# Light and heavy attention heads moved from the per-head path to the duo path

### What is the reference?

```python
def coor_descent(s, k):                      # 50 dependent steps over 1024 scores
    ...
light_out = light_local_attn(x, ...)         # 8 heads of 64, windows of 128 tokens
scores_q, idx_q = route(x, q_routing_token, 128)     # coor_descent and top_k
scores_kv, idx_kv = route(x, kv_routing_token, 256)
routed_q, routed_kv = x[idx_q], x[idx_kv]
attn = softmax(q @ k.T)                      # 8 heads of 64, 128 queries x 256 keys
routed_out = heavy_attn(routed_q, routed_kv, ...) * scores_q
return light_out + scatter(routed_out at idx_q)
```

### Which lines change?

Light and heavy attention become shapes of the duo class, without the split of queries and keys into two halves of f16 (`halves` is False: their products stay f32). One list of duos and one ring of three double banks run from the light stage to the latent one. Each light or heavy duo takes one window of 12 places in `order`, with its scores in one window, its dots in the next, and its sums and its division in the one after. The waits of the border before the light stage are cut, and the border before the causal stage is gone; one empty window is left before causal. The tail of cross-attention, the descent, the picks and the ends of the heavy heads are put at places among the windows, and ScalarE copies the picked rows out of the bank. The per-head functions (scores, maximum, exp, reciprocal, normalise, turn, weigh) are gone.

```diff
-class Attention:
...
+    def __init__(self, name, heads, nq, halves, score_packs, peaks, dot_packs):
+        self.name, self.H, self.nq, self.halves = name, heads, nq, halves
...
+    own = [(t, t * P, t * P, (t + 1) * P) for t in range(T)]
+    yield Wide("light", H8, T, False, [own], [[(0, 0, T, 0, P)]], [own])
+    yield Wide("heavy", H8, 1, False, [[(0, 0, 0, NKV)]], [[(0, 0, 1, 0, NKV)]], [[(0, 0, 0, NQ), (1, P, 0, NQ)]])
+    yield Wide("causal", H16, T, True, [[(0, 0, 0, P), (1, P, 0, 2 * P)], [(2, 0, 0, 3 * P)], [(3, 0, 0, S)]],
                [[(0, 0, 1, 0, P), (0, 1, 1, P, 2 * P)], [(0, 2, 1, 0, 3 * P)], [(0, 3, 1, 0, S)]],
...
+        def dense(st, n):
+
+            return part(arena, 6144 * (n % 2), [2, 3072]) if st is latent else part(arena, 4096 + 2560 * (n % 2), [2, 1280])
+
+        def total(st, n):
+            return part(arena, (12288 if st is latent else 9216) + 1024 * (n % 2), [2, S])
+
+        def o_store(st, j, p):
+            return {"light": o_light[j], "heavy": ho[j]}.get(st.name, o_wide)[:, p, :]
...
-        for g in range(len(all_heads) + 3):
-            scored_now = all_heads[g] if g < len(all_heads) else None
-            turned = all_heads[g - 1] if 1 <= g <= len(all_heads) else None
-            summed = all_heads[g - 2] if 2 <= g < len(all_heads) + 2 else None
-            if summed and summed[1] % summed[0].G != summed[0].G - 1:
...
-                if t == 0 and turned:
-                    order.append(("reciprocal", *turned, turned[0].nq - 1))
...
+        duos = [(st, j, p) for st in (light, heavy, causal, latent) for j in range(J) for p in range(st.H // 2)]
+        first_duo = {(st.name, j): n for n, (st, j, p) in enumerate(duos) if p == 0}
...
+        def opened(n):
+
+            return n + (n >= first_duo["causal", 0])
...
+            if n + 1 < len(duos):
+                after = duos[n + 1][0]
+                across_put(w, 3.0 if after in (light, heavy) else 20.2 if st is heavy else 5.2, "duo project", after, n + 1, 0)
+                if after is latent:
+                    across_put(w, 7.1, "duo project", latent, n + 1, 1)
+            if st in (light, heavy):
+                across_put(w, 0.0, "duo score", st, n, 0)
+                across_put(w, 0.1, "duo peaks", st, n)
+                across_put(w + 1, -0.1, "duo crest", st, n)
+                across_put(w + 1, 6.0, "duo dots", st, n, 0)
+                across_put(w + 2, 1.0, "duo sum", st, n, 0)
+                across_put(w + 2, 1.1, "take duo", st, n)
+                across_put(w + 2, 3.5, "den", st, n)
+                across_put(w + 2, 3.6, "settle", st, n)
+                continue
...
+        for at, *what in ((0.3, "untangle", cross, len(quads) - 1), (2.5, "turn out", cross, J - 1), (5.0, "end", cross, J - 1),
+                          (9.5, "end2", cross, J - 1), (12.2, "norm", light, J - 1), (12.3, "features", light, J - 1),
+                          (16.0, "norm2", light, J - 1), (17.0, "route", light, J - 1), (20.0, "descent", light, 0),
+                          (21.0, "normal", light, J - 1), (26.0, "duo value", light, J - 1, 0, 0), (32.0, "duo value", light, J - 1, 0, 1)):
+            across_put(0, at, *what)
+        for k in range(CD_STEPS - 1):
+            across_put(0, 20.5 + 0.95 * k, "descend", light, 1)
+        picks_at = 20.5 + 0.95 * CD_STEPS
+        across_put(0, picks_at, "descended", light, 0)
+        across_put(0, picks_at + 0.3, "columns", light, 0)
+        for j in range(J):
+            for r in range(2):
+                for t in range(T):
+                    across_put(0, picks_at + 1.5 + 8 * j + 4 * r + t, "pick", light, j, r, t)
+            across_put(0, picks_at + 10.6 + 8 * j, "gather", heavy, j, 0)
+            across_put(0, picks_at + 10.7 + 8 * j, "gather", heavy, j, 1)
+            across_put(0, picks_at + 11.6 + 8 * j, "duo value", heavy, j, 0, 0)
+            w = first_duo["heavy", j] + (6 if j == 0 else 6)
+            at = (4.0, 7.0, 13.0, 17.0) if j == 0 else (0.0, 6.0, 12.0, 16.0)
+            for a, what in zip(at, ("end0", "end a", "end b", "end2")):
+                across_put(w, a, what, heavy, j)
+        w = first_duo["causal", 0]
+        across_put(w, -4.5, "norm", causal, 0)
+        across_put(w, 1.0, "norm2", causal, 0)
+        across_put(w, 3.0, "normal", causal, 0)
+        across_put(w, 9.0, "duo value", causal, 0, 0, 0)
+        across_put(w, 9.1, "duo value", causal, 0, 0, 1)
...
-        order.append(("border across", causal))
...
+        for what, *k in order[order.index(("border", light)):]:
...
                     def border():
                         pe.wait_ge(quad_peaked, peaks_total)
                         pe.wait_ge(dots_exp, dots_total)
-                        pe.wait_ge(sums_taken, len(quads) // 2)
-                        pe.wait_ge(misc.free, misc.filled)
+                        pe.wait_ge(frames_made, 5)
+                        pe.wait_ge(borders_made, 1)

...
-                        mm = pe.matmul(s[:, 0:w], q[:, t * P:(t + 1) * P], keys[:, k0:k0 + w], start=True, stop=True)
-                        mm.then_inc(scores_ready.sem, 1)
...
-                    def turn(st, u, m):
-
...
+                        q, keys = q_source(st, j), k_sources(st, j)[0][1]
+                        pe.matmul(banks[0][:, 0:st.nq * P], q_weight(st, p), q, start=True, stop=True)
+                        pe.matmul(banks[1][:, 0:keys.shape[-1]], k_weight(st, p), keys, start=True, stop=True).then_inc(duo_projected if st.halves else keep_filled, 1)
...
+                    def product(out_, h, st, n, kind, tile, other, start):
+
+                        own = slice(64 * h, 64 * h + 64)
+                        if not st.halves:
+                            q, keys = q_whole[own, n % 3, :], k_whole[own, n % 3, :]
+                            a, b = (q, keys) if kind == "score" else (keys, q)
+                            yield pe.matmul(out_, a[:, tile], b[:, other], start=start, stop=True, skip_group_check=True)
+                            return
+                        for x_, y_ in HALVES:
+                            q, keys = q_duo[own, n % 3, :, :], k_duo[own, n % 3, :, :]
+                            a, b = (q, keys) if kind == "score" else (keys, q)
+                            yield pe.matmul(out_, a[:, x_, tile], b[:, y_, other], start=start and (x_, y_) == (0, 0), stop=True, skip_group_check=True)

...
+                            for mm in zip(*(product(banks[h][:, c0:c0 + k1 - k0], h, st, n, "score", slice(t * P, (t + 1) * P), slice(k0, k1), e == 0) for h in range(2))):
+                                mm = mm[1]
...
+                        terms = []
+                        if st in (light, heavy):
+                            terms = [(dense(st, n), 128 * k, 128 * k + st.nq * P, 0) for k in range(1 if st is light else 2)]
...
+                        for e, (src, c0, c1, q0) in enumerate(terms):
+                            for h in range(2):
+                                mm = pe.matmul(bk[64 * h:64 * h + 64, q0:q0 + c1 - c0], ones_f[:, 0:64], src[:, h, c0:c1], start=(e == 0), stop=True, skip_group_check=True)
...
                    def duo_project(st, n, piece):
+                        if not st.halves:
+                            at = slot2("duo project", st, n, piece)
+                            n_q, n_k = st.nq * P, k_sources(st, duos[n][1])[0][1].shape[-1]
+                            act.activation(q_whole[:, n % 3, 0:n_q], bank[at][:, 0:n_q], ACT.Copy, scale=Q_SCALE[st.name])
+                            act.activation(k_whole[:, n % 3, 0:n_k], bank[at + 1][:, 0:n_k], ACT.Copy).then_inc(kept, 1)
...
+                    def pick(j, r, t):
+
+                        if t:
+                            return
+                        bk = drain(misc, ("pick", j, r))
+                        if j:
+                            act.wait_ge(hot_ready, r + 1)
+                        act.activation(picked[r], bk[:, :], ACT.Copy).then_inc(misc.free, 1)
...
-                        dve.reciprocal(share[n % 2], bk[:, :]).then_inc(misc.free, 1)
+                        w = st.nq * P
+                        dve.reciprocal(share(st, n)[:, 0:w], bk[:, 0:w]).then_inc(misc.free, 1)
...
+                        st, j, p = duos[n]
+                        w = st.nq * P
...
+                        o = o_store(st, j, p)[:, 0:w]
+                        pool.tensor_tensor(o, o, share(st, n)[:, 0:w], ALU.mult).then_inc(duo_settled, 1)
...
-                    def normalise(st, u, t):
-                        pr = probs_of(st, ug, st.tile(t))
-                        pool.tensor_scalar(pr, pr, rden[:, ug % 2, t:t + 1], 1.0, ALU.mult, ALU.mult).then_inc(probs_ready.sem, 1)
```

More of the change, by code:

```diff
@@ L147, in decoder @@
         self_, cross = narrow_shapes()
-        light, heavy = shapes()
-        causal, latent = wide_shapes()
+        light, heavy, causal, latent = wide_shapes()
```

(108 more changed lines are left out.)

493 lines of the change are left out of this document (119 added, 374 removed).

### Where does the old version spend its time?

One profiled execution on the slowest core, in us unless ns is written; L12 is line 12 of the kernel. 1 busy time (PEld: TensorE's weight loads), 2 busy tenths in 40 slices (PEclk: granted clock), 3 DMA queues, 4 the chain that ended last, 5 costly groups with the idle time before them and its releaser, 6 DMA issues. The chain is left out here.

```text
span 2303.9 us, 32872 instructions
## 1 busy us (share of the span) xinstructions
PE 1997.6 (87%) x12772; PEld 849.2 (37%) x12772; DVE 1406.1 (61%) x2801; ACT 885.9 (38%) x1492; POOL 806.8 (35%) x842
## 2 busy tenths in 40 slices
PE   7998767799898999898969877678999989989798
PEld 2223345444332333224623324454433323323255
DVE  5545594476776666654446547745676776766444
ACT  2544444243433443342225544342433334434321
POOL 2321231143344554661013203212333455635600
PEclk6869879899999999998979998799999999999899
DMA  3000000100001000000030000001000010000000
GB/s 109 1 1 1 1 1 1 44 1 1 1 1 55 1 1 1 1 1 0 5 115 1 1 1 1 1 1 44 1 1 1 1 55 1 1 1 1 1 1 10
DMA packets 24399, 27.02 MB, mean 12 GB/s; under 512 B 2885, under 2 KB 20398, under 8 KB 23726
## 3 DMA queue, kind: packets, MB, share of 16 engines
q1 hardware_dynamic: 24238, 24.83, 3.5%
HBM read 23.77 MB, written 1.05 MB: 11 GB/s over the span
## 5 line engine op out<-in xcount | busy, mean ns | idle before, releaser
L1871 DVE TENSOR_REDUCE peaks<-psum 128x2 f32<-128x1024 f32 (+3 forms) x320 | 308.0, 972 | 233.4 <-PE psum L1304 151.4
L1529 ACT ACTIVATE arena<-psum 128x1024 f32<-128x1024 f32 (+2 forms) x288 | 280.9, 975 | 290.9 <-PE psum L1334 290.9
L1353 PE MATMUL psum<-arena,v_arena 128*64 128x512 f32 (+4 forms) x1280 | 303.0, 561 | 0.4
L1886 DVE RECIPROCAL hx<-psum 128x512 f32<-128x512 f32 x64 | 214.9, 3358 | 104.8 <-PE psum L1367 104.8
L1329 PE MATMUL psum<-qk 64*128 64x512 f16 (+4 forms) x1920 | 235.5, 352 | 30.4 <-DVE qk L1863 10.4
L2192 POOL TENSOR_TENSOR arena<-arena 128x1024 f32<-128x1024 f32 x96 | 225.6, 2350 | 69.2 <-ACT arena L1529 65.2
L2201 POOL TENSOR_TENSOR o_arena<-o_arena,hx 128x512 f32<-128x512 f32 x64 | 81.1, 1267 | 473.6 <-DVE hx L1886 473.6
L1818 DVE TENSOR_REDUCE peaks<-psum 128x4 f32<-128x616 f32 (+2 forms) x160 | 150.4, 947 | 121.2 <-PE psum L982 56.0
L1304 PE MATMUL psum<-qk 64*128 64x512 f16 (+4 forms) x2304 | 213.5, 306 | 10.8 <-DVE qk L1863 7.9
L2166 POOL TENSOR_SCALAR arena<-arena,rden 128x128 f32<-128x128 f32 (+1 forms) x160 | 84.0, 526 | 307.7 <-DVE rden L1912 307.5
L2140 POOL TENSOR_TENSOR rstd<-ve,neg_half 128x4 f32<-128x4 f32 x40 | 40.6, 1016 | 384.9 <-DVE ve L1729 378.1
(11 more groups left out here) (301 smaller groups left out, 3492.8 us busy)
## 6 DMA issues: line engine op xcount, KB each, us to landing
w_b<-in_w_e SPq DMA_DIRECT2D x4, 1024.0 KB, 7.0
w_b<-in_w_qkv SPq DMA_DIRECT2D x2, 1536.0 KB, 9.6
w_a<-in_w_kv SPq DMA_DIRECT2D x2, 1024.0 KB, 5.7
x_t<-in_x_t SPq DMA_DIRECT2D x4, 256.0 KB, 3.0
x<-in_x SPq DMA_DIRECT2D x4, 256.0 KB
w_a<-in_w_kvl SPq DMA_DIRECT2D x2, 512.0 KB, 4.7
w_b<-in_w_o SPq DMA_DIRECT2D x2, 512.0 KB, 10.5
w_a<-in_w_ql SPq DMA_DIRECT2D x2, 512.0 KB, 3.5
```

Of the source, the lines that this page charges most:

```text
L1353: mm = pe.matmul(sums_bank[64 * h:64 * h + 64, q0:q1], v_wide[0:rows_, k, P * p + 64 * h:P * p + 64 * h + 64], dense[n % 2][0:rows_, h, at ...
L1529: act.activation(dense[n % 2][0:rows_, :, c0:c1], psum[0:rows_, at:at + 2, 0:c1 - c0], ACT.Exp).then_inc(duo_exp, 1)
L1871: ins = dve.tensor_reduce(dst, src, AXX, ALU.max, negate=True)
L1886: dve.reciprocal(share[n % 2], bk[:, :]).then_inc(misc.free, 1)
```

### How long did it take before?

| What | Value |
|---|---|
| Time, median of 3 | 2298.23 us |
| Profiled execution, its own time / span of its trace | 2305.46 us / 2303.9 us |
| TensorE busy (share of the span) | 1997.6 us (87%) |
| VectorE busy | 1406.1 us (61%) |
| ScalarE busy | 885.9 us (38%) |
| GpSimd busy | 806.8 us (35%) |
| Light and heavy stage of the first pass, in the timeline | 241 to 432 us |
| First causal duo projected: ScalarE's first copy after it, and its idle time before | at 442.23 us, 11.90 us |
| Exponentials of neighbouring heavy heads, undisturbed (ScalarE at 382.09, 384.12, 386.16 us) | 2.03 us apart |

### What happened to the run time?

The edit cost 1.3% of the run time.

The changed kernel takes 2338.20 us (median of 4 runs, 2334.48 to 2345.57) against 2305.54 us for the kernel before (median of 4): a ratio of 1.0133, with a 95% interval of 1.0082 to 1.0183. It is slower by 32.7 us, where I had forecast 2266 us.

A forecast was written before the change was run, and what follows sets the result against it. No one engine was taken to bound the whole stage: VectorE bounds the descent, latency the heads and norms behind it. Terms -25 + 8 + 5 were given as -12 to -20 us a pass; -16, twice, gave 2266 us, range 2225 to 2303.

The forecast's parts named there:

- The light half: Light attention, bound by VectorE: 28 us and eight copies (about 5 us) leave, 44 us come; net plus 5 us a pass.
- the 49 descent steps: Descent in the light half: its 49 steps on VectorE stay as they were.
- My 0.9 us for the peaks of a duo: Light half on VectorE: peaks estimated at about 0.9 us for each of eight duos.
- The transition: From heavy heads into causal: overlapped ends let causal begin 30 us earlier; net minus 22 us a pass, the larger part.
- a gap of some 20 us at TensorE before causal: Before causal in the kernel before: TensorE taken to have a gap of some 20 us.
- the 3.5 us I had guessed: Heavy half: a duo takes 3.5 us against 2 x 2.03 us for a pair of heads; 3 us less over eight.
- The work moved into causal: Causal windows, where TensorE is full: about 8 us of its work lands there each pass.
- -25 + 8 + 5: Sum of terms over the light and heavy stage into causal: given as -12 to -20 us a pass, taken as -16.
- The way to the other side: Reciprocals lengthen light half 15 us a pass, causal begins no earlier, about 2325 us; slower by over 1% given 0.12.

### Why was the prediction wrong?

**The main cause** is VectorE's wide reciprocal in the light half, which cost what the new structure gained there. The old path took one reciprocal of 128x1 (0.154 us) per tile, the duo path takes one of 128x512 (3.36 us) per duo, eight in each pass. With these cut to 8 columns and all else kept, the kernel took 2291.81 us instead of 2338.20: it was faster than the kernel before by 0.8% (ratio 0.9921), and the passes lost 26.2 and 23.0 us for 8 x 3.36 = 26.9 us removed (2.7 us of the 26.2 lie ahead of the first such reciprocal). The reverse agrees: eight such reciprocals added to the kernel before made its passes 24.1 and 26.8 us longer (ratio 1.0287).

A second cost is as large as the loss itself and stays when the reciprocals are cut: causal attention, from its first projection to its sixteenth and last division, takes 17.5 us more a pass. Counted from the last maxima of cross-attention, a fixed point ahead of the light stage, the changed kernel reaches causal only 0.6 and 4.4 us earlier than the kernel before; with the reciprocals cut it is 26.5 and 27.0 us. So the reciprocals took the gain that was to pay for the work moved into causal.

**The light half: right engine, wrong size.** I had said that VectorE bounds the descent, that it would lose about 33 us of work a pass and gain 44, and that 5 us would remain after stalls. The descent alone, from its first step to its last, went from 45.8 to 60.1 us. Two errors made the term small. First, I balanced VectorE's work over the light half, but its share within the descent decides: four reciprocals, 13.4 us, came into a stretch in which VectorE was busy 44.92 of 46.60 us, and cutting them shortened it by 12.4 us. Second, I took the rest of the half to have slack. It has little, since TensorE waits for the reciprocal to free the bank that the next duo's crest (the row maxima that are subtracted in the dots) needs: with the reciprocals cut, the way from the last pick to the first causal projection shrank from 74.8 to 66.1 us. I had also let the 49 descent steps stay as they were, and they grew by 3.6 us: the one that ran beside GpSimd's multiplication of a settled duo took 1.63 us instead of 0.74, four times a pass. My 0.9 us for the peaks of a duo was too much; they took 0.4 us. Against all this stood a gain: the tail of cross-attention overlaps better, and the descent began 6.4 and 10.8 us earlier.

**The transition: the largest step that failed.** I expected causal to begin 30 us earlier by a faster heavy half and an overlapped end. I had read a gap of some 20 us at TensorE before causal. There is no such gap: from 366 to 456 us of the kernel before TensorE is idle for 21.0 us in all, in pieces of at most 2.9 us, and the wait of 11.90 us is ScalarE's. From the last pick to the first causal projection TensorE was busy 62.56 of 79.50 us, so 17 us of idle time were all that overlap could win there; it still idles 14 us in the changed kernel. That stretch took 74.8 / 75.0 us instead of 80.6 / 78.5, a gain of 5.8 and 3.5 us. A heavy duo doesn't take the 3.5 us I had guessed, but 4.1 us, no less than the two heads it replaces (2 x 2.03 us). (Even with 3.5 us, eight duos would have saved 4.5 us and not the 3 I wrote.) ScalarE's exponentials of three neighbouring heavy duos in the changed kernel (start, length):

```profile
380.36 0.60 ACT L1296 ACTIVATE arena<-psum 128x512 f32<-128x512 f32 x1 [0.91 <-PE psum L1090]
...
384.46 0.60 ACT L1296 ACTIVATE arena<-psum 128x512 f32<-128x512 f32 x1 [0.91 <-PE psum L1090]
...
388.55 0.60 ACT L1296 ACTIVATE arena<-psum 128x512 f32<-128x512 f32 x1 [0.91 <-PE psum L1090]
```

And three light duos weren't settled when the picks ended: their reciprocals start at 351.24, 358.82 and 367.74 us, so the heavy duos didn't run free before 372 us. I had not followed the list that far.

**The work moved into causal: right in kind, half its size.** I had charged 8 us for what lands behind the first causal scores. From the first causal projection to the sixteenth causal division it took 244.3 us instead of 226.8, so 17.5 us. TensorE's busy time up to the third causal division rose from 20.45 + 22.71 = 43.2 us to 31.41 + 26.65 = 58.1 us. Making two of the moved pieces cheap (the values of causal part 0 and the output projection of part 1, in bf16) left the 244 us at 243.3 and 244.4 (2345.20 us, ratio 1.0160); doing that and moving two of VectorE's normalisations of part 1 brought it to 234.4 us (2320.91 us, ratio 1.0056). So up to 10 of the 17.5 us come from TensorE's cheaper work and the places of the normalisations together. Their shares weren't taken apart, as the places weren't changed alone, and the cause of the other 7.5 us stays open.

**The sum.** I had written -25 + 8 + 5. The -25 already holds the 5 of the light half (-30 + 5), so the terms give -17 us a pass. That is close to the -16 I took, so the slip didn't move the forecast; the sizes of the terms did.

**The way to the other side that I had named came true in its first half.** It had VectorE paying 3.36 us for each light reciprocal and causal beginning no earlier, at 2325 us. Counted from the last maxima of cross-attention, causal began only 0.6 and 4.4 us earlier (209.8 and 206.2 us after, 210.4 and 210.7 before). Its own terms don't give its time, though: no gain before causal and 8 us in it make 2298 + 16 = 2314 us. That its 2325 lies nearer to the 2338 measured is luck. I gave this too little chance, although the row of the reciprocal and the row of the full VectorE were both before me.

**A theory of mine that fell:** that the places of the work in the single list held the light half up. With the picks spread out and half of them put among the heavy duos, the kernel took 2339.02 us (ratio 1.0153) and the descent still 60.1 us. A few us a pass can still hang on the places.

### What carries over to other kernels?

When an operation is made per group instead of per tile, price it by what it costs in the stretch where its engine is already full: there four reciprocals of 3.36 us cost 12.4 us of time, although the engine was busy only 61% of the span. Then ask which buffer the slow instruction holds, since the bank under it made TensorE wait also where VectorE had room. Before counting on idle time, look whether it is one gap or many small ones. Work that moves across a border to hide a chain is paid on the other side, and making it cheaper brought nothing there by itself.

### What did the runs show of the hardware?

VectorE's normalisation (four instructions of 128x128 from SBUF to SBUF) took 1.11 to 1.28 us in quiet stretches of both kernels, and 4.07 us in the changed kernel while GpSimd ran additions. VectorE, GpSimd and TensorE there, by the timeline:

```profile
467.59 4.07 DVE L1481 TENSOR_SCALAR xs<-x,mv,rstd 128x128 f32<-128x128 f32 x4
471.70 0.69 DVE L1595 SCALAR_TENSOR_TENSOR qk<-psum,qk 128x512 f16<-128x512 f32 x1
```

```profile
467.75 1.27 POOL L1892 TENSOR_TENSOR o_arena<-o_arena,arena 128x512 f32<-128x512 f32 x1 [3.82 <-DVE arena L1622]
468.98 1.80 POOL L1874 TENSOR_TENSOR arena<-arena 128x768 f32<-128x768 f32 x1
470.86 0.73 POOL L1875 TENSOR_TENSOR arena<-arena 128x256 f32<-128x256 f32 x1
```

```profile
473.04 0.82 PE L1056 MATMUL psum<-qk 64*128 64x256 f16 x6 [3.97 <-DVE qk L1597]
```

The four end at 471.66 us, just when GpSimd's third addition has ended (471.59), and TensorE waits 3.97 us for the halves that VectorE makes after them. The Trainium skill's page "SBUF — State Buffer", section "Who interferes with whom", says that `tensor_scalar` can enter a mode with two ports, and that VectorE in such a mode and GpSimd exclude each other for a whole instruction. The trace agrees: 4.07 us beside 3.80 us of additions, against 1.11 us without. The kernel before makes the same two normalisations in 1.11 to 1.12 us, before its first causal division, where GpSimd has nothing to add yet (its first addition starts at 460.00 us, the second normalisation at 457.15).

The descent shows the same in a smaller way. Its step, `scalar_tensor_tensor` of 34x512 with two inputs in SBUF, took 1.62 to 1.64 us in the four cases where GpSimd multiplied a settled duo beside it, against 0.74 us otherwise. With the reciprocals cut the four slow steps were still there (1.62 to 1.63 us), so they belong to the multiplication and not to the reciprocal. In the kernel before no step took over 0.8 us:

```profile
256.62 1.64 DVE L1658 SCALAR_TENSOR_TENSOR route<-route,cd 34x512 f32<-34x512 f32 x1
258.30 0.74 DVE L1658 SCALAR_TENSOR_TENSOR route<-route,cd 34x512 f32<-34x512 f32 x1
```

```profile
256.10 1.62 POOL L1892 TENSOR_TENSOR o_arena<-o_arena,arena 128x512 f32<-128x512 f32 x1 [15.48 <-DVE arena L1622]
```

What I had also not expected is how little the light half can hide: 26.9 us of VectorE's time, removed or added, moved each pass by 23.0 to 26.8 us.
